# First attention of a two-layer kernel: two steps per turn of TensorE's loop, four score banks and one relative bank

## The edit

TensorE's loop goes over pairs of steps. Each kind of work is done for both steps before the next kind: both steps' relative scores, both turns, any projection, both content scores, both relative values, both value sums. There are four score banks (0, 1, 5, 6), so the relative scores of step n wait for the exponential of step n-4, not n-3. The relative sums have bank 7 alone. The projections and the spread of the inverse go to bank 4, which the value sums use, at other steps. The loops of VectorE and ScalarE keep their order, but for the steps of these extras.

```diff
-REL_AT, VAL_AT, INV_AT, SPREAD_AT, FIN_AT = 25, 28, 67, 76, 88
-PREP_AT = (17, 21, 29, 33)
+REL_AT, VAL_AT, INV_AT, SPREAD_AT, FIN_AT = 23, 28, 67, 78, 88
+PREP_AT = (17, 30, 34, 46)
...
-        neg_max = sb("neg_max", [P, 3])
+        neg_max = sb("neg_max", [P, 4])
...
         def prep_bank(i):
-            return W[(4 + i) % 8] if i < NPREP else W[7 if (i - NPREP) % HQ < 2 else 6]
+            return W[(4 + i) % 8] if i < NPREP else W[4]
...
         def scores_bank(n):
-            return W[(0, 1, 5)[n % 3]]
+            return W[(0, 1, 5, 6)[n % 4]]
...
         def inverse_bank(lb):
-            return W[7] if lb < NLB - 1 else W[5]
+            return W[4] if lb < NLB - 1 else W[5]
...
-                if n >= 3:
-                    pe.wait_ge(exp_ready, n - 2)
+                if n >= 4:
+                    pe.wait_ge(exp_ready, n - 3)
...
-                if m % (UG * CT) == 0 and j >= 2:
-                    pe.wait_ge(rel_taken, j - 1)
...
+                if m % (UG * CT) == 0 and j:
+                    pe.wait_ge(rel_masked, j)
...
-                    ins = pe.matmul(W[6 + j % 2][32 * pair:32 * pair + 2 * DK, P * (g % UG):P * (g % UG) + P],
+                    ins = pe.matmul(W[7][32 * pair:32 * pair + 2 * DK, P * (g % UG):P * (g % UG) + P],
...
-            for step in range(NS + T_VAL + len(V_ITEMS)):
-                if step < NS:
-                    relative_scores(step)
-                if 0 <= step - T_TURN < NS:
-                    turn(step - T_TURN)
...
+            for first in range(0, NS + T_VAL + len(V_ITEMS), 2):
+                pair = (first, first + 1)
+                for step in pair:
+                    if step < NS:
+                        relative_scores(step)
+                for step in pair:
+                    if 0 <= step - T_TURN < NS:
+                        turn(step - T_TURN)
+                for step in pair:
+                    i = prep_of(step)
+                    if i is not None:
...
+                        product(i)
...
+                for step in pair:
+                    if step < NS:
+                        content_scores(step)
+                for step in pair:
+                    if 0 <= step - T_REL < NS:
+                        relative_values(step - T_REL)
+                for step in pair:
+                    for j in range(NU):
+                        at = step - T_VAL - 16 * j
+                        if 0 <= at < len(V_ITEMS):
+                            for m in range(sum(V_ITEMS[:at]), sum(V_ITEMS[:at + 1])):
+                                value_sums(j, m)
```

More of the change, by code:

```diff
@@ L648, in row_max @@
                 dve.wait_ge(scores_ready, n + 1)
-                dve.tensor_reduce(neg_max[:, n % 3:n % 3 + 1], scores_bank(n), AX.X, ALU.max, negate=True).then_inc(max_ready, 1)
+                dve.tensor_reduce(neg_max[:, n % 4:n % 4 + 1], scores_bank(n), AX.X, ALU.max, negate=True).then_inc(max_ready, 1)
             def mask_relative(j):
@@ L655, in mask_relative @@
                 dve.wait_ge(rel_ready, j + 1)
-                src = W[6 + j % 2].rearrange("p (g l b h) -> p g l b h", g=UG, l=2, b=B)
+                src = W[7].rearrange("p (g l b h) -> p g l b h", g=UG, l=2, b=B)
                 dve.tensor_scalar(r_tmp[:, 0], src[:, :, 0], m_l2[:, 0:1], None, ALU.mult)
@@ L1040, in exp @@
                 act.wait_ge(max_ready, n + 1)
-                act.activation(probs[:, n % 3, :], scores_bank(n), ACT.Exp, bias=neg_max[:, n % 3:n % 3 + 1],
+                act.activation(probs[:, n % 3, :], scores_bank(n), ACT.Exp, bias=neg_max[:, n % 4:n % 4 + 1],
                                accum_out=row_sum[:, b, g:g + 1]).then_inc(exp_ready, 1)
@@ L1292, in value_sums @@
                         pe.wait_ge(val_taken, j)
+                    lb = j // UG
+                    if lb < NLB - 1:
+                        pe.wait_ge(pr_done, NPREP + HQ * lb + (1, 3, 4, 4)[j % UG])
                 lo = slot_of(UG * j)
@@ L1304, in spread_inverse @@
                 pe.wait_ge(inv_done, lb + 1)
-                pe.wait_ge(rel_taken, UG * (lb + 1))
+                pe.wait_ge(val_taken, UG * (lb + 1) if lb < NLB - 1 else UG * lb)
                 for lane in range(QG):
@@ new lines, in _ @@
+            for first in range(0, NS + T_VAL + len(V_ITEMS), 2):
[9 more added lines that the diff above has]
+                    if i is not None:
+                        lb, a = (i - NPREP) // HQ, (i - NPREP) % HQ
+                        pe.wait_ge(pr_done, i)
+                        if a == 0 and lb:
+                            pe.wait_ge(inv_kept, lb)
+                        if a or lb:
+                            pe.wait_ge(val_taken, UG * lb + (0, 1, 1, 2)[a])
+                        product(i)
+                    lb, at = divmod(step - SPREAD_AT, 64)
+                    if lb >= 0 and at == 0 and lb < NLB - 1:
+                        spread_inverse(lb)
+                for step in pair:
[10 more added lines that the diff above has]
+                                value_sums(j, m)
```

## What the kernel has to compute

```python
rel_pos = jnp.arange(L)[None, :] - jnp.arange(L)[:, None] + (MAX_LEN - 1)
rel_k = relative_k[rel_pos]
rel_v = relative_v[rel_pos]
scale = 1.0 / np.sqrt(dk).astype(np.float32)
scores = jnp.einsum('bhld,bhrd->bhlr', Q, K) * scale
scores = scores + jnp.einsum('bhld,lrd->bhlr', Q, rel_k)
attn = jax.nn.softmax(scores, axis=-1)
out = jnp.einsum('bhlr,bhrd->bhld', attn, V)
out = out + jnp.einsum('bhlr,lrd->bhld', attn, rel_v)
```

## Where the time went without the edit

| | |
|---|---|
| median of 3 runs | 978.35 us (972.42 to 1028.11) |
| the profiled execution's own time | 971.27 us |
| its span | 969.4 us |
| PE busy, whole span | 748.9 us (77%) |
| stretch 100 to 150 us: PE, DVE, ACT, POOL busy | 50.00, 33.71, 29.29, 15.41 us |
| stretch 300 to 350 us: PE, DVE, ACT, POOL busy | 50.00, 32.67, 28.21, 15.98 us |
| granted TensorE clock in both stretches | 1.00 |

### Profiler output for the unedited kernel

The page is one execution under the profiler, slowest core; times in us unless marked ns, Lnnn a source line. Parts: engine busy times, 40 slices in busy tenths (PEclk is TensorE's granted clock), DMA queues, the critical chain, the costliest instruction groups (busy, mean ns, idle before and its releaser), DMA issues.

```text
span 969.4 us, 22377 instructions
## 1 busy us (share of the span) xinstructions
PE 748.9 (77%) x8869; PEld 503.0 (52%) x8869; DVE 546.5 (56%) x1244; ACT 408.3 (42%) x980; POOL 284.8 (29%) x305
## 2 busy tenths in 40 slices
PE   4829999999999999999999544670588984268850
PEld 3405666665566656666666343660454563268750
DVE  5706666667656676666666772113667568624322
ACT  3606555655555565555654313430223231033320
POOL 0013332322233233332331005526042420033215
PEclk9959999999999999999999856875689896579995
DMA  8430033010410104002000115771000000079843
GB/s 298 59 40 1 2 52 50 2 23 2 74 28 2 23 6 82 15 9 76 2 2 2 22 44 149 224 170 50 3 1 2 0 1 25 21 246 285 272 139 81
DMA packets 36613, 62.72 MB, mean 65 GB/s; under 512 B 8816, under 2 KB 24432, under 8 KB 36400
## 3 DMA queue, kind: packets, MB, share of 16 engines
q1 hardware_dynamic: 25632, 51.33, 19.6%
q0 software_dynamic: 2688, 5.51, 3.3%
q10 hardware_dynamic: 8208, 4.66, 1.6%
HBM read 52.83 MB, written 8.65 MB: 63 GB/s over the span
## 4 chain that ended last, share of the span: by engine, by line
PE 66%; DMA 13%; DVE 11%; POOL 4%; issue 3%; ACT 1%; SPq 1%; ACTq 0%; POOLq 0%; DVEq 0%
PE banks L1178 15%; PE banks L1237 14%; PE banks L1244 9%; DMA ring<-in_experts_dram 7%; PE banks L1279 6%; PE banks L1295 6%; DMA q<-query_halves 3%; POOL x_norm L492 3%; PE banks L1389 2%; PE banks L1465 2%; PE banks L1495 2%; PE banks L1211 2%; PE banks L1486 2%; PE banks L1400 1%; PE banks L1386 1%
## 5 line engine op out<-in xcount | busy, mean ns | idle before, releaser
L1041 ACT ACTIVATE probs<-banks,neg_max 128x512 f32<-128x512 f32 x256 | 176.1, 688 | 211.7 <-DVE neg_max L649 211.1
L649 DVE TENSOR_REDUCE neg_max<-banks 128x1 f32<-128x512 f32 x256 | 175.7, 686 | 116.0 <-PE banks L1244 115.7
L1237 PE MATMUL banks<-rel_k,q2st 128*128 128x512 f16 x512 | 156.3, 387 | 24.2 <-POOL q2st L447 22.4
L443 POOL TENSOR_TENSOR qst<-q,cst_h 128x512 f16<-128x512 f16 x64 | 66.5, 1039 | 302.7 <-PE banks L1244 297.4
L1178 PEld LDWEIGHTS banks<-cst,probs 128*128 128x128 f32 x1024 | 128.1, 141 | 49.6 <-issue 0.6
L1178 PE MATMUL banks<-cst,probs 128*128 128x128 f32 x1024 | 153.8, 273 | 0.0
L644 DVE COPY ring<-banks 128x512 f32<-128x512 f32 x128 | 88.4, 690 | 61.3 <-PE banks L1178 59.9
L1244 PE MATMUL banks<-k,qst 128*32 128x512 f16 x1024 | 102.8, 391 | 0.0
L1279 PE MATMUL banks<-ring,rel_v 128*16 128x128 f32 x2048 | 100.3, 273 | 0.3 <-DVE ring L644 0.3
L447 POOL TENSOR_TENSOR q2st<-q,cst_h 128x512 f16<-128x512 f16 x64 | 88.0, 1375 | 35.6 <-DMA q<-query_halves 35.6
L1048 ACT COPY ring<-banks 128x512 f32<-128x512 f32 x128 | 74.0, 578 | 2.6 <-PE banks L1178 1.5
(11 more groups left out here) (196 smaller groups left out, 1019.5 us busy)
## 6 DMA issues: line engine op xcount, KB each, us to landing
ring<-in_experts_dram SPq DMA_DIRECT2D x23, 836.0 KB, 5.9
ring<-in_experts_dram SPq DMA_DIRECT2D x29, 321.0 KB, 3.9
q<-query_halves SPq DMA_DIRECT2D x64, 128.0 KB
rel_v<-in_rel_v_dram SPq DMA_DIRECT2D x1, 3584.0 KB, 17.2
results_by_expert<-k ACTq DMA_DIRECT2D x52, 64.0 KB, 3.7
tokens<-x_norm SPq DMA_DIRECT2D x8, 256.0 KB, 2.2
q<-in_x_dram SPq DMA_DIRECT2D x4, 256.0 KB, 5.0
query_halves<-q SPq DMA_DIRECT2D x8, 128.0 KB, 2.1
```

The lines of the kernel that those rows point to most:

```text
L443: pool.tensor_tensor(qst[:, u], bc(q4[:, lb % 2].rearrange("p b q l -> p (b q) l")[:, :, lanes].unsqueeze(3), shape), bc(m_h4.unsqueeze(1) ...
L649: dve.tensor_reduce(neg_max[:, n % 3:n % 3 + 1], scores_bank(n), AX.X, ALU.max, negate=True).then_inc(max_ready, 1)
L1041: act.activation(probs[:, n % 3, :], scores_bank(n), ACT.Exp, bias=neg_max[:, n % 3:n % 3 + 1], accum_out=row_sum[:, b, g:g + 1]).then_inc ...
L1237: pe.matmul(scores_bank(n), q2st[:, u, HQ * b:HQ * b + HQ].rearrange("p q l h -> p (q l h)"), rel_k[:, half, XW - L - QG * g:XW - QG * g], ...
```

## On the chip

Run time went up by 2.4%.

| | before | changed kernel |
|---|---|---|
| median | 975.38 us (4 runs, 967.29 to 1028.11) | 995.65 us (4 runs, 990.06 to 1003.02) |
| ratio, 95% interval | | 1.0241 (1.0130 to 1.0352) |
| profiled execution: its time, its span | 971.27, 969.4 us | 994.58, 992.7 us |
| PE busy, whole span | 748.9 us (77%) | 739.7 us (75%) |

The kernel became slower. The page's second part shows where: the PE line of the first attention (slices 4 to 22 of 40, 24.8 us each) has holes (8 and 7, then 5, then 7), where the kernel before had nines throughout. The ratios in this document leave out runs in which the chip was disturbed; the medians do not.

A forecast was written before the change was run, and what follows sets the result against it. TensorE was taken to set the time from about 80 to 545 us. Pairing's 26 us, less 13 for the ring and 6 for VectorE's extras, left about 7 us, counted from between 971 and the median: 968 us, range 949 to 984.

The forecast's parts named there:

- Two changes of mode a step, 0.10 us each, halved by pairing: On TensorE, each change between full width and column tiled costs about 0.10 us; pairing saves 0.2 us a pair, 26 us.
- The ring through ScalarE's copy: Turn, content scores, maximum, exponential, copy, turn: 3.06 us a pair against 2.86 of TensorE's work; gives back 13 us.
- VectorE's masks and sums of values delay a pair by 0.4 us: In one pair without value sums, VectorE's two more operations need about 3.5 us: 0.4 us lost sixteen times, 6 us.
- The net gain of pairing, 7 us: Whole kernel: what pairing TensorE's steps saves, less the losses to ScalarE's copy and VectorE's extra operations, about 7 us.
- the strongest way to the other side: Handovers cost 0.3 us more a pair, VectorE's extras delay two pairs in eight: some 20 us more, about 995; slower 0.06.

## Looking back

### Why the prediction was wrong

I forecast 968 us (949 to 984), most likely no difference; it took 995.65 us, 2.4% more.

- **What the change costs, and the main cause.** Besides pairing TensorE's work, the change moves the fourth of the four projections of the next 128 queries from step 33 to step 46 of every 64. Only when it is done are the queries written to DRAM and read back spread over the partitions, and that took 31 to 34 us in the changed kernel; from step 46 to the next block there are 18 steps of about 1.75 us, 31 to 32 us. In the changed kernel TensorE stopped for them 10.46, 10.12 and 1.19 us at the starts of the three later blocks, where the kernel before did not stop, and came out of the first stop at the granted clock of 0.50 (the 1.2 GHz level), four products of 512 columns in 1.69 us and not 0.87. Three runs point at it. With the last two projections put at steps 32 and 34, pairs kept, the kernel took 0.4% more than the kernel before and not 2.4% (981.79 us against 976.4, interval -0.6% to +1.4%). With the fourth projection alone put at step 46 in the kernel before, without pairs, it took 1.4% more (988.94 us, interval 0.6% to 2.2%). And the whole change without the pairing took 2.4% more (992.9 us against 970.9, interval 1.7% to 3.1%), as with it. So the late projection is the main cause: 12 to 14 of the 20 us by the medians, and more where an execution meets long transfers.
- **The same in the traced executions.** From the first relative scores to those of step 254 (they begin at 66.70 us in the kernel before and at 57.44 in the changed one, not at about 80) the kernel before took 455.3 us and the changed one 482.8, 27.5 more. The stops and the half clock after them are 24.3 of it, projections and the spread of the inverse 5.2, pauses of TensorE 4.4 and the first 16 steps 2.0; pairing took off 8.4.
- **The step that failed.** My sum had no term for the moved projections: it put them at nothing, without asking what waits for them. The diff's second changed line, `PREP_AT = (17, 21, 29, 33)` to `(17, 30, 34, 46)`, was on the page, and the transfers' size (16 of 128 KB) and their rate (about 70 GB/s while they run) were to be had from the trace. In the kernel before they are over at about 163 us, which leaves some 12 us until TensorE's first product of the next block at 176.75; 13 steps more are 22 to 23 us. In its place the runs showed stops that cost 24.3 us, half clock included.
- **Two changes of mode a step, 0.10 us each, halved by pairing: right.** TensorE goes between full width and column tiled products twice a step, and I took 0.2 us a pair for what pairing saves. A pair without value sums that nothing holds up takes 2.82 us; two single steps took 3.06. The Trainium skill, page "TensorEngine Tiling (Array Packing)", section "Key Properties", says: "Changing tiling mode (not just tile) drains the TensorE". The trace agrees, with 0.53 us from four transposes to the column tiled products where the transposes need 0.43.
- **The ring through ScalarE's copy: right in kind, too small in size.** A turn waits for ScalarE's copy of what was turned two steps before, the copy stands behind an exponential, and in a paired order that exponential waits for content scores that stand behind the turns of the pair before. I had this ring at 3.06 us a pair and a loss of 0.2 us against the pair's own work in half of the pairs, 13 us. It takes 3.13 to 3.14 us against 2.82, so 0.31 us, in four pairs of eight: 20 us. They are not quite the four I named: the first pair behind the value sums escapes it, and the first pair with value sums has it too (4.44 us, and 4.13 with the copy ahead). With the copy ahead of the exponential those four each became 0.31 us shorter, and the kernel with early projections went from 981.79 to 954.55 us, 2.2% under the kernel before (its ratio is 2.1% under, interval 1.3% to 2.9%).
- **VectorE's masks and sums of values delay a pair by 0.4 us: wrong.** The pair in which they stand took 2.82 us, and the ones around it no more than their neighbours. VectorE worked without a gap from 293.82 to 296.91 us for it, but TensorE waited for none of that.
- **The net gain of pairing, 7 us: nearly so in the steady stretches, and gone elsewhere.** 16 steps without a projection went from 27.87 to 27.34 us, 8.5 us over the stage. In the whole kernel none of it was seen (with and without pairs the time was 2.4% over the kernel before). In the traces 7.2 us of it go where my sum had nothing: the first 16 steps, and the steps with projections, where TensorE waits six times 0.97 us for the same copy of ScalarE.
- **TensorE's pauses, which no sum of mine had.** While the queries were being spread TensorE stood still with nothing named that it waits for: 4.58 us once in the changed kernel, 3.03 and 3.57 us with early projections, followed by 3 to 6 us at half clock. The three traces with single steps have one such pause each, of 1.4 to 1.8 us (for the one in the kernel before the profile names ScalarE's exponential), and the four with pairs one or two each, of 2.5 to 6.0. In all nine a 16 KB packet of a queue of kind "instruction" ended 1.4 to 1.9 us before TensorE went on, so it very likely waited for its instructions. Why they are longer with pairs no run tells.
- **The time was named, by luck.** As the strongest way to the other side I gave 995 us, by a ring dearer by 0.3 us and VectorE's extra operations. The time fits and the reason doesn't: the ring was 0.08 us dearer than read, and VectorE delayed nothing.

Why the spread is slow enough to matter can be read too. While it runs, the 16 DMA engines are busy 0.49 to 0.55 on average, and the writes with the 16 transfers of 128 KB take 26 to 35 us. The Trainium skill, page "DMA: Bandwidth & Descriptors", section "Why a DMA increments its semaphore by 16 and not by 1", says that a transfer goes over as many engines as the largest number up to 16 that divides the slowest dimension of both its sides; each of these has 8 there, so 8 of 16 engines. The busy share of about one half agrees; that more engines would shorten it was not tried.

### What to carry to other kernels

Where a change reorders one engine, go through every number of the schedule that moves with it, and for each ask who is served last by it: follow a producer past its own engine, through stores and loads, to the first wait, and compare the transfer's length with the time that is left. A diff's name does not say what it costs: here the line that moved work to a free bank cost more than the reordering that it served. And when an order is paired, write down each ring that now closes within a pair: here the copy behind an exponential cost 0.31 us in every second pair, and moving it ahead gave that back.

### What the runs showed of the hardware

- The same 2 MB of spread queries, written and read back in 16 transfers, took from 25.6 us to 34.9 us from the first issue to the start of their user within one execution (402.84 to 428.42, and 273.47 to 308.36 us, in the kernel before with the fourth projection late).
- A stop of 10.46 us left TensorE at the granted clock of 0.50 until about 184 us, 4.5 us after its work had begun again; one of 10.12 us in the same execution cost it less (0.50 until 310 us, 0.86 in the two us after it, with work from 307.68). Pauses of 3 to 4.6 us did the same, for 3 to 6 us.
- Beside its named stops TensorE paused for over 1 us nine times in seven traces, 1.4 to 6.0 us, always while the queries were being spread and at the same few places of its program (steps 110 and 180 to 185 of 256). Each time a packet of 16 KB on the queue of kind "instruction" had ended 1.4 to 1.9 us before it went on: for example at 418.27 us in the changed kernel, where TensorE went on at 420.02. One of the nine, of 1.79 us in the kernel before, the profile puts down to ScalarE's exponential. That a smaller load on the DMA engines or another place in the program would take the pauses away was not tested.
